# Rotor angles formed on TensorE, the last blocks projected by parity, and two probed blocks projected without their sum

**Profiler page.** One profiled execution on the slowest core, in us unless ns is written; L12 is line 12 of the kernel. 1 busy time (PEld: TensorE's weight loads), 2 busy tenths in 40 slices (PEclk: granted clock), 3 DMA queues, 4 the chain that ended last, 5 costly groups with the idle time before them and its releaser, 6 DMA issues.

```text
span 71.9 us, 1153 instructions; the slowest of 8 cores (70.7 to 71.9 us)
## 1 busy us (share of the span) xinstructions
PE 60.6 (84%) x305; PEld 45.1 (63%) x305; DVE 60.8 (85%) x143; ACT 58.4 (81%) x148; POOL 58.4 (81%) x66
## 2 busy tenths in 40 slices
PE   3999699479999995999999999997899959789500
PEld 1334366256675792989549868994599939489400
DVE  3089949999999999989999999999989999699350
ACT  3405548939999999999999989999999989999100
POOL 6909649997999999999998799999999989990000
PEclk9999999999999999999999999999999999999997
DMA  0519799981000000000000000000000000000013
GB/s 0 155 36 182 138 270 219 306 266 41 0 5 0 0 14 0 0 0 0 0 0 0 0 0 5 0 0 0 9 0 0 5 0 0 0 0 0 0 36 109
DMA packets 4326, 3.23 MB, mean 45 GB/s; under 512 B 352, under 2 KB 3680, under 8 KB 4320
## 3 DMA queue, kind: packets, MB, share of 16 engines
q1 hardware_dynamic: 4176, 3.15, 16.9%
q10 hardware_dynamic: 144, 0.02, 0.2%
HBM read 2.90 MB, written 0.26 MB: 44 GB/s over the span
## 4 chain that ended last, share of the span: by engine, by line
ACT 29%; PE 25%; DVE 19%; DMA 11%; issue 9%; SPq 1%; DVEq 0%; ACTq 0%
DMA wv_in<-w_v_dram 7%; PE psum L795 7%; ACT w_part L599 6%; PE psum L737 6%; PE psum L781 5%; DMA xt<-x_dram 4%; ACT h_sq L623 4%; DVE assoc L383 3%; PE psum L833 3%; ACT hT L627 3%; DVE turn_r L336 3%; PE psum L773 2%; PE psum L812 2%; ACT outer L592 2%; DVE psum L376 2%
## 5 line engine op out<-in xcount | busy, mean ns | idle before, releaser
L279 POOL TENSOR_TENSOR assoc<-assoc,trig 128x1024 f32<-128x1024 f32 x7 | 16.6, 2376 | 1.0 <-DVE assoc L388 0.9
L267 POOL TENSOR_TENSOR turned<-pos_s,rot 128x512 f32<-128x512 f32 x8 | 10.2, 1278 | 0.3
L599 ACT ACTIVATE w_part<-wo,coef 128x128 f32<-128x128 f32 x32 | 10.2, 422 | 0.0
L383 DVE TENSOR_TENSOR_SCAN assoc<-psum,assoc 128x255 f32<-128x255 f32 x16 | 10.0, 668 | 0.0
L285 POOL TENSOR_TENSOR assoc<-assoc 128x512 f32<-128x512 f32 x7 | 9.0, 1279 | 0.5
L773 PE MATMUL psum<-w_part,y 128*128 128x256 f32 x32 | 8.2, 385 | 0.9 <-POOL y L274 0.9
L781 PEld LDWEIGHTS psum<-wo,assoc 128*128 128x128 f32 x60 | 8.0, 196 | 0.4
L781 PE MATMUL psum<-wo,assoc 128*128 128x128 f32 x60 | 8.2, 280 | 0.0
L730 PE MATMUL psum<-warm_pe 128*128 128x512 bf16 x16 | 6.1, 562 | 1.2 <-DVE warm_pe L442 1.2
L376 DVE SCALAR_TENSOR_TENSOR psum<-psum,par,trig 128x512 f32<-128x512 f32 x8 | 6.0, 756 | 0.8 <-ACT trig L577 0.2
L773 PEld LDWEIGHTS psum<-w_part,y 128*128 128x128 f32 x32 | 5.6, 190 | 1.6 <-POOL y L274 1.1
(11 more groups left out here) (139 smaller groups left out, 171.6 us busy)
## 6 DMA issues: line engine op xcount, KB each, us to landing
wv_in<-w_v_dram SPq DMA_DIRECT2D x2, 256.0 KB, 6.1
wo<-w_o_dram SPq DMA_DIRECT2D x2, 256.0 KB, 7.3
wvt<-w_v_t_dram SPq DMA_DIRECT2D x1, 512.0 KB, 9.4
xt<-x_dram SPq DMA_DIRECT2D x1, 256.0 KB, 2.9
wk_in<-w_k_dram SPq DMA_DIRECT2D x1, 256.0 KB, 9.5
wu_in<-w_up_t_dram SPq DMA_DIRECT2D x1, 256.0 KB, 7.1
wd_in<-w_down_t_dram SPq DMA_DIRECT2D x1, 256.0 KB, 7.2
out_dram<-res SPq DMA_DIRECT2D x2, 128.0 KB, 2.2
```

The lines of the kernel that those rows point to most:

```text
L267: nc.gpsimd.tensor_tensor(turned[:, :, :, :], pos_s[:, c % 2, :, :].unsqueeze(2).broadcast_to((P, 2, 2, NL)), chunk_rotors(c).unsqueeze(1) ...
L279: nc.gpsimd.tensor_tensor(rows, rows, trig[:, c % NT, :, :], ALU.mult).then_inc(s_aprobe, 1)
L383: nc.vector.tensor_tensor_scan(row, ps_assoc[:, j, 0:L - 1], row, 0.0, ALU.add, ALU.add).then_inc(s_ascan, 1)
L599: nc.scalar.mul(w_part[:, c, n, :], wo[:, c, :], coef[:, c, n:n + 1]).then_inc(s_wpart, 1)
```

**Timings so far.**

- time, median of 3 runs: 74.27 us (73.83 to 80.29)
- profiled execution, its own time: 73.61 us
- span of its slowest core: 71.9 us
- PE busy: 60.6 us (84%)
- DVE busy: 60.8 us (85%)
- ACT busy: 58.4 us (81%)
- POOL busy: 58.4 us (81%)
- chain that ended last: ACT 29%, PE 25%, DVE 19%, DMA 11%, issue 9%

**Computes.**

```python
x: (8, 512, 128); one sequence per core; H, D = 16, 64; HD = 1024
xn = layernorm(x)
k_real, v = xn @ Wk, xn @ Wv                       # (512, 16, 64)
k = exp(1j * k_real * 10)
rotors = exp(1j * t[:, None, None] * freqs)
step(v, binder, probe) = real(cumsum(v * binder) * probe) / sqrt(t + 1)
out = step(v, rotors, conj(rotors)) * gate[:, 0] + step(v, conj(shift(k)), k) * gate[:, 1]
s = out.reshape(512, 1024) @ Wo
g = silu(ternary_linear(gelu(ternary_linear(xn, w_up)), w_down))
return x + s * g
```

**Modification.** The angles of the rotors (frequency times position, in turns) of the 1024 channels become eight outer products on TensorE of one row of frequencies (a new input, loaded by ScalarE's queue and scaled by ScalarE) and one row of positions; VectorE's three products go, the rounding and the remainders of all groups are done before the first block, and of the 16 warming products 12 are left, 8 ahead of the outer products and 4 behind them. One of VectorE's casts of tile sums goes to ScalarE. Blocks 0 and 5 are not summed by GpSimd; their cosine and sine rows are each projected. Block 6 is summed and projected in two halves by parity, around the even half of block 7. The parts are copied ahead of the square root, VectorE's reciprocal stands behind the last scan, and the last product with 1/sqrt(t) is done by GpSimd for the even tiles. The block 5 projection stands behind the last projection of parts; `squares`, `k_high(2)` and one weight load stand earlier.

```diff
+UNSUMMED = (0, 5)
-        t_row = sb("t_row", [P, NL])
+        t_row, freqs = sb("t_row", [1, NL]), sb("freqs", [1, C])
...
+            sp.dma_start(piece(wk_in, 2), piece(w_k, 2)).then_inc(s_wk[2], 16)
             sp.dma_start(wvt[:, :, :], w_v_t.rearrange("(a p) d -> p a d", p=P)).then_inc(s_wvt, 16)
-            sp.dma_start(piece(wk_in, 2), piece(w_k, 2)).then_inc(s_wk[2], 16)
...
             def sum_probed(c):
+                if c in UNSUMMED:
+                    return
                 pool.wait_ge(s_aprobe, c + 1)
                 rows = assoc[:, c % NP, :, :, :].rearrange("p j e l -> p j (e l)")
-                nc.gpsimd.tensor_tensor(rows[:, COS, :], rows[:, COS, :], rows[:, SIN, :], ALU.add).then_inc(s_asummed, 1)
+                for cols in (slice(0, T),) if c < CB - 2 else (slice(0, L), slice(L, T)):
+                    nc.gpsimd.tensor_tensor(rows[:, COS, cols], rows[:, COS, cols], rows[:, SIN, cols], ALU.add).then_inc(s_asummed, 1)
...
+            pool.wait_ge(s_silu, 2)
+            nc.gpsimd.tensor_tensor(parity(gt[:, :, :], EVEN), parity(gt[:, :, :], EVEN), parity(inv_sqrt_t.unsqueeze(2).broadcast_to((P, R, DM)), EVEN), ALU.mult).then_inc(s_gate[EVEN], 1)
...
         @block.vector
-            def rotor_turns(g):
-                first, stop = ROTOR_GROUPS[g]
-                blocks = slice((first - PH_END) // NL, (stop - PH_END) // NL)
-                count = blocks.stop - blocks.start
-                nc.vector.tensor_tensor(ps_turns[g][:, 0:stop - first].rearrange("p (c l) -> p c l", l=NL), ps_times.unsqueeze(1).broadcast_to((P, count, NL)),
-                                        freq_turns[:, blocks].unsqueeze(2).broadcast_to((P, count, NL)), ALU.mult).then_inc(s_rx, 1)
...
             def split_sums(a):
                 cols = slice(a * L, (a + 1) * L)
-                dve.wait_ge(s_tr_pd, a + 1)
-                nc.vector.tensor_copy(xpd[0][:, cols], ps_tiles[a]).then_inc(s_pdhi, 1)
-                dve.wait_ge(s_pdhi, a + 1)
+                if a == 0:
+                    dve.wait_ge(s_tr_pd, 1)
+                    nc.vector.tensor_copy(xpd[0][:, cols], ps_tiles[a]).then_inc(s_pdhi[0], 1)
+                dve.wait_ge(s_pdhi[a], 1)
...
-            dve.wait_ge(s_trow, 1)
-            nc.vector.tensor_copy(ps_times, t_row[:, :]).then_inc(s_tps, 1)
...
-            dve.wait_ge(s_tps, 1)
-            rotor_turns(1)
             rotor_r(0)
             rotor_abs()
...
-            rotor_turns(2)
-            coefficients()
+            rotor_r(1)
+            rotor_r(2)
...
-            rotor_turns(3)
-            rotor_r(1)
+            coefficients()
+            rotor_r(3)
...
-                if c == 7:
-                    dve.wait_ge(s_heps, 1)
-                    nc.vector.reciprocal(h_rinv[:, :], h_rms[:, 2, :]).then_inc(s_rinv, 1)
                 scan_assoc(c)
...
-                if c == 0:
-                    rotor_r(2)
-                    rotor_r(3)
...
+            dve.wait_ge(s_heps, 1)
+            nc.vector.reciprocal(h_rinv[:, :], h_rms[:, 2, :]).then_inc(s_rinv, 1)
             odd_rows = assoc[:, (CB - 1) % NP, :, ODD, :]
...
         @block.scalar
-                for r in range(R):
+                for r in (0, 2, 1, 3):
                     nc.scalar.activation(gt[:, r, :], ps_ff[0][:, r * DM:(r + 1) * DM], ACT.Silu, scale=h_rinv[:, r:r + 1]).then_inc(s_silu, 1)
-                for r in range(R):
-                    act.wait_ge(s_silu, r + 1)
-                    nc.scalar.mul(gt[:, r, :], gt[:, r, :], inv_sqrt_t[:, r:r + 1]).then_inc(s_gate, 1)
+                for n, r in enumerate((1, 3)):
+                    act.wait_ge(s_silu, n + 3)
+                    nc.scalar.mul(gt[:, r, :], gt[:, r, :], inv_sqrt_t[:, r:r + 1]).then_inc(s_gate[ODD], 1)

             act.dma_start(par[:, :], params).then_inc(s_par, 16)
+            act.dma_start(freqs[:, :], freq_row).then_inc(s_freqs, 16)
...
+            act.wait_ge(s_freqs, 16)
+            nc.scalar.mul(freqs[:, :], freqs[:, :], 1.0 / TWO_PI).then_inc(s_tfreqs, 1)
             rotor_n(0)
             rotor_n(1)
             rotor_trig(0)
             k_high(0)
+            rotor_n(2)
+            rotor_n(3)
...
             whole(1)
+            act.wait_ge(s_tr_pd, 2)
+            nc.scalar.copy(xpd[0][:, L:T], ps_tiles[1]).then_inc(s_pdhi[1], 1)
             rotor_abs(1)
             rotor_trig(1)
+            k_high(2)
             whole(2)
             key_trig(1)
             outer_scaled(0)
-            k_high(2)
-            rotor_n(2)
-            rotor_n(3)
             for c in range(CB):
...
+                if c == 5:
+                    for r in range(1, R):
+                        squares(r)
                 if c + 2 < CB:
                     key_trig(c + 2)
...
                 if c == 5:
-                    for r in range(1, R):
-                        squares(r)
                     part_weights(7)
                 if c == 6:
                     act.wait_ge(s_trig, through(CB - 1))
                     nc.scalar.copy(ps_probe, trig[:, (CB - 1) % NT, :, 0:L]).then_inc(s_probe, 1)
+                    act.wait_ge(s_parts, CB)
+                    nc.scalar.copy(parts[:, :, :].rearrange("p n m -> p (n m)"), ps_parts).then_inc(s_copied, 1)
                     act.wait_ge(s_hss, R)
                     nc.scalar.activation(h_rms[:, 1, :], h_sum[:, :], ACT.Sqrt, scale=1.0 / FF).then_inc(s_hroot, 1)
...
-                    act.wait_ge(s_parts, CB)
-                    nc.scalar.copy(parts[:, :, :].rearrange("p n m -> p (n m)"), ps_parts).then_inc(s_copied, 1)
             silu()
...
         @block.tensor
-            def project_summed(c):
-                pe.wait_ge(s_asummed, c + 1)
-                for e in (EVEN, ODD):
-                    last_product = project_assoc(c, e, assoc[:, c % NP, :, e, :], 1)
-                last_product.then_inc(s_passoc, 1)
+            def project_parity(c, e):
+                if c in UNSUMMED:
+                    pe.wait_ge(s_aprobe, c + 1)
+                else:
+                    pe.wait_ge(s_asummed, sum(b not in UNSUMMED for b in range(c + 1)) + (c == CB - 2 and e == ODD))
+                return project_assoc(c, e, assoc[:, c % NP, :, e, :], 2 if c in UNSUMMED else 1)
+
+            def project_probed(c):
+                project_parity(c, EVEN)
+                project_parity(c, ODD).then_inc(s_passoc, 1)
...
+            def rotor_turns(g):
+                first, stop = ROTOR_GROUPS[g]
+                blocks = range((first - PH_END) // NL, (stop - PH_END) // NL)
+                for n, c in enumerate(blocks):
+                    last_product = nc.tensor.matmul(ps_turns[g][:, n * NL:(n + 1) * NL], freqs[:, c * P:(c + 1) * P], t_row[:, :], start=True, stop=True)
+                last_product.then_inc(s_rturns, 1)
...
-            warm_up(WARMERS)
+            warm_up(WARMERS - 8)
+            pe.wait_ge(s_trow, 1)
+            pe.wait_ge(s_tfreqs, 1)
+            for g in (1, 2, 3):
+                rotor_turns(g)
+            warm_up(4)
...
-                if 0 < c < CB - 1:
-                    project_summed(c - 1)
+                if 0 < c < CB - 2:
+                    project_probed(c - 1)
...
                     for p in POSITION_AT[c - 1][1:] if c == 6 else POSITION_AT[c - 1]:
                         project_parts(p)
+                if c == CB - 2:
+                    project_probed(c - 1)
...
             for r in range(R):
                 spread(r)
+            project_parity(CB - 2, EVEN)
             pe.wait_ge(s_last, 1)
             project_assoc(CB - 1, EVEN, last, 2)
-            project_summed(CB - 2)
+            project_parity(CB - 2, ODD)
             pe.wait_ge(s_last, 3)
             project_assoc(CB - 1, ODD, assoc[:, (CB - 1) % NP, :, ODD, :], 1).then_inc(s_out, 1)
```

More of the change, by code:

```diff
@@ L94, in of_time, with build @@
     return row.rearrange("p (e l a) -> p e a l", e=2, a=2)[:, r % 2, r // 2, :]
-def build(nc, x, params, w_k, w_v, w_v_t, w_o, w_up_t, w_down_t, out):
+def build(nc, x, params, freq_row, w_k, w_v, w_v_t, w_o, w_up_t, w_down_t, out):
     ctx = ExitStack()
@@ L171, in build @@
         ps_turns = (ps_pd, ps_share, ps_parts, ps_total)
-        ps_times = ps_v[:, 0:NL]
         ps_out = ps_total.rearrange("p (r m) -> p r m", m=DM)
-        s_x, s_par, s_wvt, s_wu, s_wd = (sem(n) for n in ("x_in", "params_in", "w_v_t_in", "w_up_in", "w_down_in"))
+        s_x, s_par, s_freqs, s_wvt, s_wu, s_wd = (sem(n) for n in ("x_in", "params_in", "freqs_in", "w_v_t_in", "w_up_in", "w_down_in"))
         s_wk, s_wv, s_wo = ([sem(f"{name}_in_{n}") for n in range(count)] for name, count in (("w_k", 3), ("w_v", 2), ("w_o", 2)))
@@ L178, in build @@
         s_stats, s_aggr, s_veps, s_rstd, s_q = (sem(n) for n in ("stats_done", "aggr_done", "var_eps_done", "rstd_done", "q_steps"))
```

(31 more changed lines are left out.)

**After the run.** Run time went up by 5.2%.

The changed kernel takes 77.75 us (median of 4 runs, 77.04 to 77.95). Against the kernel before, the ratio is 1.052 with a 95% interval of 1.045 to 1.058: it is slower by 5%, about 3.8 us, and lies outside the forecast range. (The ratio leaves disturbed runs of either kernel out, so it is not the quotient of the two medians.) The profiled execution took 77.67 us.

The account below looks back on a forecast made before the run. The prediction took four engines busy 81 to 85%, with a chain changing engine every few microseconds; 0.7 us from upstream less a 0.4 us worse tail gave 0.3 us, plus a little for the root wait: 73.6 us, range 72.4 to 74.7.

Parts of the forecast that it names:

- a little: At the square root: a small unsized gain from VectorE's removed wait for the root, added to the 0.3 us sum.
- The step that failed: Kernel start: three rotor products and their rounding fit before 10 us, where the chain waits for the values' weights; no cost given.
- credited 0.3 us: Chain on TensorE from 17.3 to 24.8 us, starting when the third keys' fraction is done: 0.3 us gained there.
- The path that was named for a slower time: Start: frequency row late, transposes queue behind rotor products, early credit lost, doubled block stands on the end: about 75.0 us.
- The tail: Behind the last y: TensorE's row 8.0 us against 6.5, last y 1.1 us sooner, so 0.4 us worse.
- The upstream credits: Ahead of the last y's end: 0.7 us by the last blocks, about 1.1 us from dropping block 5's sum on GpSimd.

**Why the prediction was wrong.**

The forecast was 73.6 us, 0.7 us under the 74.27 us of before (its sum gave 0.3 us and "a little"); the kernel took 77.75 us, ratio 1.052 (1.045 to 1.058).

**The main cause** is the start of TensorE. The change cut the warming products ahead of the first useful work from 16 to 8 and put eight one-row products behind them. On three of the eight cores of the profiled execution TensorE's clock had not risen from its lower level by then. It did not rise during the one-row products either, so they took 3.75 us instead of the 2.02 on a core whose clock had risen, the four warming products behind them 1.89 us, and on the slowest core the transposes of the input began at 10.23 us, before at 7.13. The third block's keys came 2.79 us late, and nothing behind won that back. On the other five cores the clock had risen but fell again behind the one-row products; they reached those keys at 15.06 to 16.04 us, where before all eight did at 13.56 to 14.77. The runs that show it: putting only the rotor angles back on VectorE, with 16 warming products, brings 74.36 us (ratio 1.006); the rotor part alone in the kernel before gives 1.037; idle one-row products in the same place, with all rotor work on VectorE as before, give 1.035; the same idle products with 128 rows give 1.005.

**The step that failed** is the first: "three rotor products and their rounding go into the stretch before 10 us, where the chain waits for the values' weights". It treated that stretch as free, on TensorE too. But the transposes stand behind these products in TensorE's one order, and on the slowest core the stretch had room for about one microsecond more, not for three: with idle 128-row products in the same place the transposes began as late as 8.24 us, and that core still had its third block's keys at 14.48 us, earlier than the 14.77 us of the slowest core before. The cut from 16 to 8 warming products ahead of this work got no price at all. Where the prediction credited 0.3 us, at TensorE's start behind the third keys' fraction, the changed kernel lost 2.63 us (19.94 against 17.31 us).

The Trainium skill, page "TensorE: Matmul & The Clock Gate", Part 1, says that "the default state is throttled, and activity releases the throttle". The trace agrees: the same products took 234 ns each on a core that had not been released and 126 ns on one that had. The same section says that for modelling "the ramp penalty is <1% of a typical kernel span". Here the measurement differs and decides: with idle one-row products, where three of the eight cores ramped late, the kernel took 76.32 us, and with idle 128-row products, where none did, 74.13 us, 3% less.

**The path that was named for a slower time** had the right place, transposes queued behind the rotor products, but the wrong reason. It wanted the row of frequencies to be late. On the slowest core the products began at 4.87 us, 0.04 us behind the warming products; the longest idle time in front of them, 0.77 us, was on a core that was not among the three late ones; and idle one-row products, which wait for no row, lost nearly as much as the rotor part alone (76.32 and 76.66 us). Its 75.0 us was too low by 2.75 us.

**The tail** was sized nearly right. TensorE's row of work behind the last `y` was put at 8.0 us against 6.5 before; it measured 7.87 us (63.81 to 71.68) in the changed kernel. That the total came so near is in part luck: it begins with 0.74 us of waiting, for the most part for ScalarE's last weights, which the sum did not have, and the work itself took 7.13 us, less than the sum had for it. With the two blocks summed again the kernel took 76.79 us (ratio 1.040), about 0.9 us less, and all of that lies behind the last `y` (6.83 us to the first gated result instead of 7.90).

**The upstream credits** were too large. I counted 1.1 us from the dropped sum of block 5 and 0.7 us from relieved engines, 1.8 us by the last `y`. Between the third block's keys and the last `y` the changed kernel gained 0.1 us. With the rotor angles back on VectorE that stretch gained 0.93 us, which the tail, 0.94 us longer there, took back. In both kernels GpSimd waited 0.53 us for VectorE's scan ahead of its second-last group of `y`, so not all of its freed time reached the last `y`. Without the new start, then, the sum would have come out near no change, but by luck: 1.8 us of gain and 1.5 us of tail were both too large (0.93 and 0.94). The start made most of the error and not all of it: the rotor part alone costs 3.7% and the rest alone 0.6%, together 4.3 of the 5.2%. The difference is no larger than the intervals of these ratios, but the traces show where it can lie. In the changed kernel the granted clock between 25 and 37 us fell to 0.81 on one die and 0.87 on the other; with either part alone it was 1.00. With the doubled blocks and the one-row products both kept, but all 12 warming products ahead of them, the clock there was 1.00 too, and the stretch took 45.58 us instead of 46.25. That the low clock took back the gain fits this, and is not shown by a run of its own.

What stays open: the 0.6% that is left with the rotor angles back. In its profiled execution the three slowest cores cast the last key weights up to 2.3 us later than the others, two of them after waits of 1.4 and 1.9 us for the load, the third because it had waited 2.1 us for the values' weights; and the change had moved this cast ahead of the third block's rounding. That this is all of the 0.6% was not tried.

**What to carry to other kernels.**

Work given to an idle-looking TensorE at the start of a kernel goes into one order, ahead of whatever is behind it, and on some cores it is paid at the lower clock (3.75 us here, not 2.02); look at what stands behind it, and price it at the lower clock. Products that are there to raise the clock are not exchangeable: one-row products in place of 128-row ones left some cores at half speed (76.32 us, with 128 rows 74.13), and one late core is enough to set the time. Read the durations of equal products on every core, not only on one.

**What the runs showed of the hardware.**

- Whether the clock has risen after 8 warming products varies from core to core within one execution: with the same instructions, three of eight cores were late in the profiled execution of the changed kernel, five of eight with the rotor part alone, three of eight with idle one-row products (transposes at 10.15 to 10.52 us). With 16 warming products (6.63 to 7.50 us), or with 128-row products behind 8 (6.96 to 8.24 us), none was late.
- The granted clock of the profile does not show a clock that has yet to rise. In the changed kernel core 2, whose products ran at 234 ns, reads 1.00 for the first 10 us (windows view):

```profile
0.00:10.00 10.00, 8.73 (x28) 5.15 (x29) 4.40 (x20) 4.51 (x10) 5.57 (x21) 1.00 0.52 132
...
25.00:37.00 12.00, 12.00 (x56) 10.00 (x55) 10.21 (x23) 10.81 (x31) 11.01 (x11) 0.81 0.01 3
```

and core 0, whose products ran at 126 ns, reads 0.88; its clock had risen and fell again behind them (transposes 1.06 us):

```profile
0.00:10.00 10.00, 8.26 (x35) 4.82 (x36) 5.29 (x25) 5.86 (x14) 5.69 (x22) 0.88 0.55 140
```

  So the slowest cores have the higher mean clock in the view of all cores (0.957 to 0.974 against 0.925 to 0.950).
- The clock also fell behind one-row products that had run at the higher level: in the changed kernel core 0's key products at 10 us took 0.41 us each, against 0.28 us before, and with all 12 warming products first the equal key products lengthened from 0.28 to 0.40 us and more near 10.5 us on the slowest core.
- Between 25 and 37 us the changed kernel has a granted clock of 0.81 on all four cores of one die; on the four of the other it is 0.81 from 25 to 33 us and back at 1.00 from 34 us (0.87 in the mean). The Trainium skill, page "TensorE: Matmul & The Clock Gate", Part 1, tells of a peak-current limiter that takes a whole die to 13/16 (81.2%) once three of its cores run dense matmuls; the 0.81 here, on whole dies whose TensorEs are all 12.00 of 12 us busy, agrees with it. It was 1.00 there on all eight cores with the blocks summed again (10.92 to 11.55 us busy), with the rotor angles back on VectorE (11.57 to 11.72) and with all warming products first (11.71 to 11.73); a lower clock lengthens the products, so the busy times are in part its effect.
